# Tokenizer: q and k made transposed with a VectorE shuffle, softmax divided behind AV; the feed-forward's base sum moved to ScalarE

## The chip, the cores and the metric

The kernel runs on one core of one Trainium2 chip, in one launch. The metric is the device time of the launch in microseconds; the median of three runs of the kernel before is 1238.95 us (1238.89 to 1240.37).

## What is computed

The reference is a small vision tower in float32. The input is 2 images of 64 x 64 tokens with 256 channels. Cut to what matters here:

```python
# tokenizer: attention in windows of 8 x 8 = 64 tokens, 8 heads of 32
qkv = xw @ qkv_w.T + qkv_b
q, k = _rope2(q), _rope2(k)              # r1 = x1 cos - x2 sin, r2 = x1 sin + x2 cos on pairs of channels
attn = softmax(q * hd**-0.5 @ k.T)
h = (attn @ v) @ proj_w.T + proj_b       # rows put back in image order
h = concat([cls_tok, h])
# layer 0
h = h + attention(layernorm(h))          # encoders, phasors, retrieval: not touched
n = layernorm(h)
w = n @ wr + br
sel = top 2047 of 4097 rows by w
h = h + n;  h[sel] = h[sel] + w[sel] * (gelu(n[sel] @ w1 + b1) @ w2 + b2)
```

## The kernel before, in words

The program runs stages one after another, each a block in which all engines run their own lists of instructions and meet at its end: tokenizer, a normaliser, encoders, phasors, retrieval, router, feed-forward. Engines wait for each other through semaphores, and the order within each engine is written out by hand. Float32 products with full precision are made of three products of "high" and "low" halves (`product`, lines 76 to 80: its matmuls all have the lines L78, L79 and L80); ScalarE copies the high half, and VectorE or GpSimd subtracts it to get the low half. Some other products go in plain float32, each recorded as two matmuls.

**Tokenizer.** The work is tiled in 64 pairs of windows (128 tokens, a pair is called a chunk below). In step s every engine works on several chunks at different lags: steps 0 to 15 are unrolled, 40 steps are a loop with 8 steps in its body, and the rest is unrolled again, up to step 72. TensorE's step is: transposes of the rotated q and k of chunk s-1 (L210, into a bank); q and k of chunk s as 128 tokens x 512 channels (six matmuls of 512 columns at L78 to L80, then one with the bias at L223); v of the chunk (six matmuls of 256 columns); the output projection of chunk s-7 (L251); AV of chunk s-3 (L258, 16 small products); the scores of chunk s-1 (L265, 16 small products); transposes of the probabilities of chunk s-2 (L274). VectorE: row sums of the exponentials (L284) and their reciprocals, 8 a row (L287); the two rotation products (L292, and L296 in two halves by even and odd channels); the row maximum of the scores (L303) and its subtraction (L306); copies of AV from the bank into image order (L314); statistics of finished rows (L319). GpSimd: the projection's bias (L382), the division of the probabilities by their sums (L385), the sum of the two rotation parts (L390), the low half of the next x tile (L372). ScalarE: the copy of transposed q and k (L415), the exponential (L418), the high half of x (L408), four copies of v (L427), copies of the projection (L431) and of the transposed probabilities (L435). At the stage's end GpSimd subtracts the low halves of the encoders' weights (L396).

**Feed-forward.** 4096 slots of gathered rows (the 2047 of each image and one filler each) are done in 8 units of 4 x 128. TensorE: the first layer in 8 pieces of 128 hidden channels (six matmuls of 512 columns each), the transposes of the next unit's rows (L1583), the second layer in four parts (a bias matmul, L1604, and 24 matmuls of 256 columns each). The second layer's first part waits piece by piece for the low half of the hidden activations (`hid_split`), which VectorE makes in `low_hid` (L1498). VectorE does pieces 0 to 3, then the next unit's `normalise` (L1480, followed by the weights' products with accumulation, L1484), then pieces 4 to 7, then the low half of the next unit's transposed rows (L1492), statistics and the results (L1507). GpSimd gathers (L1423) and scatters (L1435) rows and adds the gathered rows to the normalised ones (L1429).

Two lines of the order in the feed-forward's `unit` on VectorE:

```python
low_hid(u, range(FC // 2))
if exists(u + 1): normalise(u + 1, 1 - m)
low_hid(u, range(FC // 2, FC))
```

Of the kernel before, what the change touches and what calls it, by code (L numbers as in the profile page):

```python
# [15 lines left out]
P = 128  # L16
# [6 lines left out]
UNIT = 4  # L23
# [11 lines left out]
C_SIN = C_COS + HD  # L35
C_TRI = C_SIN + HD
# [46 lines left out]
def tokenizer(nc, g, a):  # L83

    with ExitStack() as ctx:
        sb = lambda name, shape, dt=F32: ctx.enter_context(nc.sbuf_tensor(name, shape, dt))
        sem = lambda name: ctx.enter_context(nc.semaphore(name))
        early = g["early"]  # L90
        wqkv_hl, wproj, xt, x_loaded = g["wqkv_hl"], g["wproj"], g["xt"], g["x_loaded"]
        enc_w = [early(n, m) for n, m in ((KC, NHID * P), (KC, DIM))]
        x_t, enc_hl = a["x_t"], (g["enc_w1"], g["enc_wv"])
        xt_hl = sb("xt_hl", [P, 2, 2, KC, P], F32R)
        rope_c, rope_s, qk_rot = (early(1, 2 * DIM)[:, 0] for _ in range(3))
        qk_t = early(4, P)
        v_half = early(UNIT, 2 * P).rearrange("p j (w n) -> p j w n", w=2)
        probs = early(2, HEADS * WTOK).rearrange("p j (h n) -> p j h n", h=HEADS)
        wide_qk, column, columns_wide = early(1, 2 * DIM)[:, 0], early(1, 2 * KC)[:, 0], early(2 * KC, P)
        smax = sb("smax", [P, HEADS])  # L100
        ssum = sb("ssum", [P, HEADS])
        sinv = sb("sinv", [P, HEADS])
        p_t = sb("p_t", [P, 4, 2, WTOK])
        o_t = early(2, KC * UTOK).rearrange("p e (k n) -> p e k n", k=KC)

        enc_loaded, enc_high = sem("enc_loaded"), sem("enc_high")
        x_high, x_split = sem("x_high"), sem("x_split")
        w_loaded, w_high, w_split = [sem(f"w_loaded{k}") for k in range(KC)], sem("w_high"), sem("w_split")
        const_loaded, qkb_loaded, qkb_high, qkb_step, ones_ready = sem("const_loaded"), sem("qkb_loaded"), sem("qkb_high"), sem("qkb_step"), sem("ones_ready")
        shift_loaded, columns_ready, wide_ready = sem("shift_loaded"), sem("columns_ready"), sem("wide_ready")  # L110
        late_loaded, cls_loaded, scalars_step, arguments_ready = sem("late_loaded"), sem("cls_loaded"), sem("scalars_step"), sem("arguments_ready")
        qk_ready, v_ready, tq_ready, sc_ready = sem("qk_ready"), sem("v_ready"), sem("tq_ready"), sem("sc_ready")
        pt_ready = sem("pt_ready")
        rope_done, rope_added, v_copied, qkt_copied = sem("rope_done"), sem("rope_added"), sem("v_copied"), sem("qkt_copied")
        max_done, sub_done, exp_done, sum_done = sem("max_done"), sem("sub_done"), sem("exp_done"), sem("sum_done")
        inv_done = sem("inv_done")
        p_ready, pt_copied, out_copied = sem("p_ready"), sem("pt_copied"), sem("out_copied")
        h_copied, h_shifted = sem("h_copied"), sem("h_shifted")

        ps_qk, ps_vh, ps_tq, ps_pt = g["bank"][0:4]  # L120
# [3 lines left out]
        ps_av = [head_bank[c][:, P:2 * P] for c in range(KC)]  # L124
        ps_wide = [head_bank[c][:, DIM:2 * DIM] for c in range(2)]
# [3 lines left out]
        cos = const[:, C_COS:C_COS + HD]  # L129
        sin = const[:, C_SIN:C_SIN + HD]  # L130
        ones_r, bias_qk, wide_proj = g["ones_r"], g["bias_qk"], g["wide_proj"]
        LAST, PROJ, SHIFT, STAT = NPAIR, 7, 8, 9
        WIDE, SCALARS = 4, 12
# [4 lines left out]
        def steps(eng, step):  # L138

            TURN = 2 * UNIT  # L140
# [8 lines left out]
        def next_x(s, i, split):  # L149

            if not isinstance(s, int) or s + 1 < LAST:
                split(s + 1, (i + 1) % (2 * UNIT))

        def o_rows(c, i):

            pair, e = i % UNIT, i // UNIT
            return o_t[:, e, c, :].rearrange("p (r w n) -> p w r n", r=WIN, w=WIN)[:, 2 * pair:2 * pair + 2]

        with nc.Block() as block:
            @block.sync  # L160
            def _(sp):
# [3 lines left out]
                def row(dst, i, n, loaded):  # L165
                    sp.dma_start(dst, a["bias"][i:i + n].rearrange("(o r) d -> o (r d)", o=1).to_broadcast([P, n * DIM])).then_inc(loaded, 16)
                first_x(0)
                for k in range(KC):
                    sp.dma_start(wqkv[:, k], a["qkv_w"][k * P:(k + 1) * P, :]).then_inc(w_loaded[k], 16)
                row(wide_qk, 0, 2, qkb_loaded)  # L170
                sp.dma_start(const[:, 0:C_TRI], a["const"][:, 0:C_TRI]).then_inc(const_loaded, 16)
                for j in range(1, UNIT):
                    first_x(j)

# [6 lines left out]
                row(wide[:, W_OUT, :], 5, 1, shift_loaded)  # L181
                for w, name in zip((*enc_w, g["enc_w2"]), ("enc_w1", "enc_wv", "enc_w2")):
# [10 lines left out]
                with sp.Fori(1, NUNIT) as u:  # L193
                    for j in range(UNIT):

                        sp.wait_ge(x_split, u * UNIT + j - 3)
                        sp.dma_start(xt[:, j, :, :], x_t[:, bass.ds(u, 1), j * P:(j + 1) * P]
                                     .rearrange("(k p) a n -> p k (a n)", p=P)).then_inc(x_loaded[j], 16)

            @block.tensor  # L200
            def _(pe):
                def step(s, i):
                    j = i % UNIT
                    if live(s, 1):
                        pe.wait_ge(rope_added, s)
                        if isinstance(s, int) and s == 1:
                            pe.wait_ge(const_loaded, 16)
                        after(pe, qkt_copied, s - 1)
                        for c in range(4):
                            t = nc.tensor.transpose(ps_tq[:, c * P:(c + 1) * P], qk_rot[:, c * P:(c + 1) * P], ident)  # L210
# [1575 lines left out]
```

## Time and profile before

| | |
|---|---|
| Median of three runs | 1238.95 us |
| The profiled execution | 1239.53 us, its span 1237.7 us, so 1.8 us lie around the span |
| Busy share of the span | TensorE 87%, VectorE 59%, ScalarE 49%, GpSimd 37% |
| Mean granted TensorE clock | 0.928 of full speed |
| Tokenizer | 0 to 386.9 us of the span |
| Feed-forward | 993 us to the end |

A busy share tells what an engine did on average over stages with different limits; for a change in one stage the waits and the order of the work in that stage have to be read. A matmul's duration overlaps the next one's, so the cost of a group of matmuls is the distance from its first start to the next group's start.

### The profile page before, as it was taken

How to read it: one execution, taken by the hardware profiler on the slowest of the kernel's cores; microseconds unless marked ns; L12 is line 12 of the kernel's file. 1: busy time of each engine (PE TensorE's matmuls, PEld its weight loads, DVE VectorE, ACT ScalarE, POOL GpSimd, SP SyncE). 2: the span in 40 equal slices, each digit the busy share in tenths (PEclk: the TensorE clock that was granted, in tenths of full speed). 3: DMA queues.
4: the chain of work that ended last, by engine and by line, in shares of the span. 5: the costliest groups of instructions: out<-in, count | busy, mean ns of one | idle time of the engine just before them, and what ended most of it. 6: DMA issues, size and time to landing. Idle time of an engine off the chain costs nothing. (4 is left out here: it accounts for less than half of the span.)

```text
span 1237.7 us, 31105 instructions
## 1 busy us (share of the span) xinstructions
PE 1073.8 (87%) x10951; PEld 915.7 (74%) x10951; DVE 731.9 (59%) x1967; ACT 608.5 (49%) x1409; POOL 456.3 (37%) x773
## 2 busy tenths in 40 slices
PE   6999999999985999999999189999981149899996
PEld 4777777777764999999999167788771138888885
DVE  5678777777772432222221658888888845565442
ACT  4665656656553445454544434444447325544432
POOL 3566666666653111111110033333530043333421
PEclk9999999999997999999999679999995559989998
DMA  5100000000000000000000001012105211111100
GB/s 168 28 24 28 23 25 25 21 25 22 26 3 1 1 1 0 0 0 0 0 0 1 8 1 52 34 66 88 51 35 187 102 51 35 35 35 34 43 19 25
DMA packets 43546, 40.93 MB, mean 33 GB/s; under 512 B 4788, under 2 KB 40408, under 8 KB 43480
## 3 DMA queue, kind: packets, MB, share of 16 engines
q1 hardware_dynamic: 40408, 31.66, 7.9%
q0 software_dynamic: 3072, 8.39, 2.1%
q8 instruction: 41, 0.67, 0.2%
q14 instruction: 25, 0.20, 0.1%
HBM read 19.07 MB, written 20.98 MB: 32 GB/s over the span
## 5 line engine op out<-in xcount | busy, mean ns | idle before, releaser
L615 DVE TENSOR_TENSOR xn_t<-bank,xn_t 128x512 fp32r<-128x512 f32 (+1 forms) x33 | 22.6, 683 | 197.4 <-ACT xn_t L660 197.4
L674 ACT ACTIVATE hid<-bank,enc_b 128x256 f32<-128x256 f32 (+1 forms) x231 | 109.1, 472 | 58.8 <-PE bank L80 58.8
L78 PE MATMUL bank<-xn_t,enc_w 128*128 128x256 f32 (+1 forms) x462 | 132.9, 288 | 1.5 <-DVE xn_t L615 1.5
L427 ACT ACTIVATE V<-bank 64x128 f32<-64x128 f32 x256 | 69.4, 271 | 131.3 <-PE bank L251 117.6
L80 PE MATMUL bank<-xn_t,enc_w 128*128 128x256 f32 (+1 forms) x462 | 129.2, 280 | 0.0
L79 PE MATMUL bank<-xn_t,enc_w 128*128 128x256 f32 (+1 forms) x462 | 129.1, 279 | 0.0
L651 POOL TENSOR_TENSOR h<-h,bias_wide 128x512 f32 (+2 forms) x33 | 42.1, 1274 | 235.8 <-DVE xn L608 235.8
L385 POOL TENSOR_TENSOR V<-V,sinv 128x512 f32<-128x512 f32 x64 | 66.7, 1043 | 105.8 <-DVE sinv L287 105.8
L78 PE MATMUL bank<-wqkv_hl,xt_hl 128*128 128x512 f32 (+1 forms) x256 | 94.3, 368 | 8.7 <-DVE wqkv_hl L333 7.0
L78 PEld LDWEIGHTS bank<-xn_t,enc_w 128*128 128x128 f32 x462 | 87.7, 190 | 7.4 <-issue 5.5
L390 POOL TENSOR_TENSOR V<-V 128x512 f32<-128x512 f32 x64 | 81.2, 1269 | 27.1 <-DVE V L296 27.1
L78 PE MATMUL bank<-ffn_hl,ffn_hid 128*128 128x256 f32 x256 | 78.7, 307 | 11.4 <-DVE ffn_hid L1498 11.4
L79 PE MATMUL bank<-wqkv_hl,xt_hl 128*128 128x512 f32 (+1 forms) x256 | 87.8, 343 | 0.0
L80 PEld LDWEIGHTS bank<-xn_t,enc_w 128*128 128x128 f32 x462 | 87.7, 190 | 0.0
L79 PEld LDWEIGHTS bank<-xn_t,enc_w 128*128 128x128 f32 x462 | 87.6, 190 | 0.0
L80 PE MATMUL bank<-wqkv_hl,xt_hl 128*128 128x512 f32 (+1 forms) x256 | 87.5, 342 | 0.0
L303 DVE TENSOR_REDUCE smax<-bank 128x8 f32<-128x512 f32 x64 | 44.3, 691 | 58.3 <-PE bank L265 58.2
L980 POOL TENSOR_TENSOR kq<-trig,gg 128x40 f32 (+1 forms) x65 | 16.4, 252 | 163.4 <-PE bank L1018 119.5
L79 PE MATMUL bank<-ffn_hl,ffn_hid 128*128 128x256 f32 x256 | 76.0, 297 | 0.0
L80 PE MATMUL bank<-ffn_hl,ffn_hid 128*128 128x256 f32 x256 | 75.8, 296 | 0.0
L1435 POOL DMA_INDIRECT out<-f_res,idx x32 | 31.8, 995 | 115.6 <-DVE f_res L1507 110.7
L251 PE MATMUL bank<-V 128*128 128x256 f32 x256 | 67.5, 386 | 5.2 <-DVE V L314 2.8
(316 smaller groups left out, 3155.2 us busy)
## 6 DMA issues: line engine op xcount, KB each, us to landing
V<-in_x_t SPq DMA_DIRECT2D x64, 128.0 KB, 2.2
rows<-h SPq DMA_DIRECT2D x16, 512.0 KB
out<-h SPq DMA_DIRECT2D x16, 512.0 KB
ffn_raw<-in_ffn_w SPq DMA_DIRECT2D x2, 1024.0 KB, 8.1
V<-in_enc_w SPq DMA_DIRECT2D x1, 896.0 KB, 6.9
V<-in_qkv_w SPq DMA_DIRECT2D x2, 384.0 KB, 3.9
f_h<-rows,idx POOLq DMA_INDIRECT x32, 2.8
out<-f_res,idx POOLq DMA_INDIRECT x32, 2.4
```

The source lines that it names most:

```text
L78: nc.tensor.matmul(out, lhs[HI], rhs[HI], start=start, stop=False)
L79: nc.tensor.matmul(out, lhs[HI], rhs[LO], start=False, stop=False)
L80: return nc.tensor.matmul(out, lhs[LO], rhs[HI], start=False, stop=stop)
L251: t = nc.tensor.matmul(ps_proj, o_t[:, (i - PROJ) // UNIT % 2, k, at:at + P], wproj[:, k, :], start=(k == 0), stop=(k == KC - 1))
L303: nc.vector.tensor_reduce(top, scores, AX_X, ALU.max).then_inc(max_done, 1)
L385: nc.gpsimd.tensor_tensor(probs[:, j % 2], probs[:, j % 2], sinv[:, :].unsqueeze(2).to_broadcast([P, HEADS, WTOK]), ALU.mult).then_inc(p_r ...
L390: nc.gpsimd.tensor_tensor(qk_rot, rope_c, rope_s, ALU.add).then_inc(rope_added, 1)
L427: t = nc.scalar.activation(v_half[c * WTOK:(c + 1) * WTOK, j, w, :], ps_v[w * WTOK:(w + 1) * WTOK, c * P:(c + 1) * P], ACT.Copy)
L615: nc.vector.tensor_tensor(xn_t[:, m, LO, :, 0:n], tokens(u, ps_t), high(xn_t[:, m, HI, :, 0:n]), ALU.subtract).then_inc(xt_split, 1)
L651: nc.gpsimd.tensor_tensor(rest, rest, wide[:, W_OUT, :].unsqueeze(1).to_broadcast([P, w, DIM]), ALU.add)
L674: nc.scalar.activation(hid[:, c, 0:n], ring[c % RING][:, 0:n], ACT.Gelu, bias=b1[:, c:c + 1]).then_inc(gelu_done, 1)
L1435: nc.gpsimd.indirect_dma_start(rows, bass.IndirectOffsetOnAxis(ap=places(u, i), axis=0), res[:, u % 2, i, :], None, bounds_check=last_row, ...
```

## The change

In the tokenizer q and k are made transposed: a weight piece of 128 channels is the stationary operand, and the 512 tokens of a unit of four chunks move past it, so that the four steps of a unit make the four pieces q0, q1, k0, k1 for all its tokens. The transposes L210, their copy L415 and the bias matmul L223 go away. The rotation is now along partitions: VectorE adds the bias and multiplies by the cosine in one operation, moves each partition's neighbour in with a shuffle, and adds and multiplies by the sine in another; GpSimd sums the two. The probabilities stay undivided: 16 small matmuls with ones give the row sums, spread over the head's 32 partitions; VectorE takes the reciprocal of all 128 x 256 of them and multiplies AV by it on the way out of the bank. L284, L287 and L385 go away. Lags are longer: scores 5 steps behind, transposed probabilities 6, AV 7, projection 11, statistics 13, so the last step is number 76. The input x is split five steps ahead, and the first product of a unit waits for all four tiles. In the feed-forward the base sum goes from GpSimd to ScalarE, as hc * (rstd + 1) - mean * rstd, `normalise` is done in pieces between the first low halves, and the weights' products (`weigh`) come behind `low_xt`.

```diff
-        LAST, PROJ, SHIFT, STAT = NPAIR, 7, 8, 9
+        SCORE, PT, AV, PROJ, SHIFT, STAT = 5, 6, 7, 11, 12, 13      # SPLIT = 5, WIDE 4 -> 2
@@ tensor @@
-                    if live(s, 1):
-                        pe.wait_ge(rope_added, s)
-                            t = nc.tensor.transpose(ps_tq[...], qk_rot[:, c * P:(c + 1) * P], ident)
+                    if live(s, AV) or live(s, SCORE):
+                        after(pe, sub_done, s - SCORE if live(s, SCORE) else LAST)
+                        after(pe, out_copied, s - AV if live(s, AV) or isinstance(s, int) and s < AV else LAST)
...
+                    if live(s, PT):
+                        pe.wait_ge(exp_done, p + 1)
+                            t = nc.tensor.transpose(ps_pt[...], probs[:, m % 2, 2 * c:2 * c + 2, :], ident)
+                    if live(s, AV):
...
+                        for w in range(2):
+                            for q in range(4):
+                                for c in range(KC):
+                                    t = nc.tensor.matmul(ps_sum[c][q * HD:(q + 1) * HD, w * WTOK:(w + 1) * WTOK],
+                                                         const[c * WTOK:(c + 1) * WTOK, C_ONES:C_ONES + HD],
+                                                         p_t[c * WTOK:(c + 1) * WTOK, m % 2, q, w, :], start=True, stop=True)
...
+                        if j == 0:
+                            pe.wait_ge(x_split, s + UNIT)
+                        after(pe, z_moved, s - 1)
+                            t = product(nc, ps_z[i % 2], parts(lambda e: wqkv_hl[:, e, k, j * P:(j + 1) * P]),
+                                        parts(lambda e: xt_hl[turn(i)][:, e, k, :]), k == 0, k == KC - 1)
-                        nc.tensor.matmul(ps_qk[:, :], ones_r[:, :], bias_qk[:, :], start=False, stop=True)
@@ vector @@
-                        nc.vector.tensor_reduce(ssum[:, :], probs[:, j % 2], AX_X, ALU.add)
-                        nc.vector.reciprocal(sinv[:, :], ssum[:, :])
+                        nc.vector.reciprocal(sinv[:, :, :], sums).then_inc(inv_done, 1)      # 128 x 256, from the banks
+                        dve.wait_ge(inv_done, s - AV + 1)
                         for c in range(KC):
-                            t = nc.vector.tensor_copy(o_rows(...), ps_av[c]...)
+                            t = nc.vector.tensor_tensor(o_rows(c, m), ps_av[c]..., sinv[:, c, :]..., ALU.mult)
+                        nc.vector.scalar_tensor_tensor(out=windows(rope_c[:, m]), in0=windows(ps_z[m]), scalar=qkb[:, 0, j:j + 1], in1=cos, op0=ALU.add, op1=ALU.mult)
+                        nc.vector.stream_shuffle(rope_s[:, m], ps_z[m], [lane ^ 1 for lane in range(32)]).then_inc(z_moved, 1)
+                        dve.wait_ge(z_moved, s + 1)
+                        nc.vector.scalar_tensor_tensor(out=windows(rope_s[:, m]), in0=windows(rope_s[:, m]), scalar=qkb[:, 1, j:j + 1], in1=sin, op0=ALU.add, op1=ALU.mult)
@@ gpsimd @@
-                        nc.gpsimd.tensor_tensor(probs[:, j % 2], probs[:, j % 2], sinv..., ALU.mult)
+                        nc.gpsimd.tensor_tensor(qk_t[:, turn(i), j], rope_c[:, m], rope_s[:, m], ALU.add)
@@ scalar @@
-                        nc.scalar.activation(qk_t[:, :, :], ps_tq..., ACT.Copy)
@@ sync: x of unit 1 is loaded before the encoders' weights; qkv_w comes in three pieces of 256 columns @@
@@ feed_forward, gpsimd @@
-                    nc.gpsimd.tensor_tensor(res[:, u % 2, :, :], hc[:, u % 2, :, :], xn[:, :, :], ALU.add)
@@ feed_forward, scalar, behind high_xt(u + 1) @@
+                    for i in range(UNIT):
+                        n = nc.scalar.activation(res[:, m, i, :], hc[:, m, i, :], ACT.Identity, bias=base_shift[:, i:i + 1], scale=base_scale[:, i:i + 1])
@@ feed_forward, vector, unit @@
-                    low_hid(u, range(FC // 2))
-                    if exists(u + 1): normalise(u + 1, 1 - m)
-                    low_hid(u, range(FC // 2, FC))
+                    for c in range(FC):
+                        low_hid(u, c)
+                        if exists(u + 1):
+                            if c == 0: scale(u + 1)
+                            elif c <= UNIT: normalise(u + 1, 1 - m, c - 1)
                     if exists(u + 1):
                         low_xt(u + 1)
+                        weigh(u + 1, 1 - m)
```

## Rows read from the trace of the kernel before

**Rows 1.** Busy time by engine, a stretch of the tokenizer's loop: PE, PEld, DVE, ACT, POOL; then clock, DMA share, GB/s.

```profile
217.00:248.00 31.00, 30.65 (x523) 23.23 (x522) 23.88 (x57) 19.27 (x53) 21.50 (x24) 1.00 0.07 21
```

**Rows 2.** Timeline of TensorE, one step: start us, us, engine, line, out<-in.

```profile
200.29 1.02 PE L251 MATMUL bank<-V 128*128 128x256 f32 x4
...
201.25 0.46 PE L258 MATMUL bank<-p_t,V 64*32 64x64 f32 x32
...
201.63 0.50 PE L265 MATMUL bank<-V 32*64 32x64 f32 x32
...
202.65 0.66 PE L210 MATMUL bank<-const,V 128*128 128x128 f32 x4
...
203.34 0.50 PE L78 MATMUL bank<-wqkv_hl,xt_hl 128*128 128x512 f32 x1
...
204.83 0.40 PE L223 MATMUL bank<-bias_qk,ones_r 128*128 128x512 f32 x1
...
205.07 0.28 PE L78 MATMUL bank<-wqkv_hl,xt_hl 128*128 128x256 f32 x1
```

**Rows 3.** Timeline of VectorE in the same step.

```profile
202.24 0.69 DVE L303 TENSOR_REDUCE smax<-bank 128x8 f32<-128x512 f32 x1 [0.99 <-PE bank L265]
...
202.97 0.69 DVE L306 TENSOR_TENSOR V<-bank,smax 128x512 f32<-128x512 f32 x1
...
203.57 0.48 DVE L314 COPY V<-bank 128x128 f32<-128x128 f32 x2
...
203.97 0.42 DVE L319 BATCH_NORM_STATS2 raw<-h  x1
```

**Rows 4.** Groups by line and form, VectorE, whole span: xcount | busy, mean ns | idle.

```profile
L287 DVE RECIPROCAL sinv<-ssum 128x8 f32<-128x8 f32 x64 | 13.0, 204 | 2.7
...
L573 DVE SCALAR_TENSOR_TENSOR post<-post 128x512 f32<-128x512 f32 x3 | 2.1, 689 | 0.1
...
L1475 DVE RECIPROCAL f_rstd<-f_std 128x4 f32<-128x4 f32 x8 | 1.4, 172 | 0.4 <-ACT f_std L1540 0.4
...
L497 DVE RECIPROCAL rstd<-var 128x65 f32<-128x65 f32 x1 | 0.6, 565 | 0.3 <-ACT var L502 0.3
...
L322 DVE COPY V<-V 128x512 f32<-128x512 f32 x1 | 0.5, 474 | 0.0
...
L592 DVE RECIPROCAL rpos<-posn 128x32 f32<-128x32 f32 x1 | 0.3, 339 | 0.0
```

**Rows 5.** Groups by line, GpSimd, 202.2 to 312.02 us.

```profile
L372 POOL TENSOR_TENSOR xt_hl<-V,xt_hl 128x256 fp32r<-128x256 f32 x20 | 14.5, 727 | 0.0
```

**Rows 6.** Timeline: the tokenizer's first product, first and last row maximum, and GpSimd's last work.

```profile
6.98 0.76 PE L78 MATMUL bank<-wqkv_hl,xt_hl 128*128 128x512 f32 x1 [6.98 <-DVE wqkv_hl L333]
...
18.94 0.69 DVE L303 TENSOR_REDUCE smax<-bank 128x8 f32<-128x512 f32 x1 [0.50 <-PE bank L265]
...
365.26 0.69 DVE L303 TENSOR_REDUCE smax<-bank 128x8 f32<-128x512 f32 x1 [0.89 <-PE bank L265]
...
381.74 3.96 POOL L396 TENSOR_TENSOR enc_w<-V,enc_w 128x1792 fp32r<-128x1792 f32 x1
```

**Rows 7.** Timeline of one unit of the feed-forward.

```profile
1094.97 0.40 PE L78 MATMUL bank<-f_xn_t,ffn_hl 128*128 128x512 f32 x1
...
1105.83 2.61 DVE L1484 SCALAR_TENSOR_TENSOR f_prod<-f_xn,th 128x256 f32<-128x256 f32 x1
...
1106.68 0.36 PE L1604 MATMUL bank<-bias_ffn,ones_r 128*128 128x256 f32 x1
...
1110.05 0.39 PE L78 MATMUL bank<-ffn_hl,ffn_hid 128*128 128x256 f32 x1 [1.58 <-DVE ffn_hid L1498]
...
1119.32 0.28 PE L1604 MATMUL bank<-bias_ffn,ones_r 128*128 128x256 f32 x1
...
1122.31 0.40 PE L78 MATMUL bank<-f_xn_t,ffn_hl 128*128 128x512 f32 x1
```

**Rows 8.** Busy time by engine, two microseconds behind that wait; columns as in rows 1.

```profile
1112.00:1114.00 2.00, 2.00 (x12) 2.00 (x11) 2.00 (x6) 0.00 (x0) 0.00 (x0) 0.50 0.00 0
```

More of the change, by code:

```diff
@@ L124, in tokenizer @@
         ps_av = [head_bank[c][:, P:2 * P] for c in range(KC)]
+        ps_sum = [head_bank[c][:, 2 * P:3 * P] for c in range(KC)]
+        sums = g["psum"][:, 4 * 512:6 * 512].rearrange("p (c z) -> p c z", c=KC)[:, :, 2 * P:3 * P]
         ps_wide = [head_bank[c][:, DIM:2 * DIM] for c in range(2)]
@@ L212, in step @@
[L212 to L223 removed]
+                    if isinstance(s, int) and s == SCORE:
+                        pe.wait_ge(wide_ready, 1)
+                        pe.wait_ge(late_loaded, 7 * 16)
@@ L224, in step @@
+                    if isinstance(s, int) and s == 0:
+                        pe.wait_ge(w_split, 2)
                     if live(s, 0) or live(s, PROJ):
                         after(pe, v_copied, s if live(s, 0) else LAST)
-                        if live(s, PROJ):
-                            after(pe, h_copied, s - PROJ)
-                        if live(s, 0):
-                            for k in range(KC):
-                                t = product(nc, ps_v, parts(lambda c: xt_hl[:, j % 2, c, k, :]),
-                                            parts(lambda c: wqkv_hl[:, c, k, 2 * DIM:3 * DIM]), k == 0, k == KC - 1)
@@ L232, in step @@
-                    if live(s, 1):
-                        pe.wait_ge(qkt_copied, s)
-                        after(pe, sub_done, s - 1)
-                    if live(s, 3):
-                        pe.wait_ge(pt_copied, s - 2)
-                        if not live(s, 0):
-                            pe.wait_ge(v_copied, s - 2)
-                    if live(s, 4) or live(s, PROJ):
-                        after(pe, out_copied, s - 3 if live(s, 4) else LAST)
+                        after(pe, h_copied, s - PROJ)
@@ new lines, in step @@
+                    if live(s, 0):
+                        for k in range(KC):
+                            t = product(nc, ps_v, parts(lambda e: x_part(i, e)[:, k, :]),
+                                        parts(lambda e: wqkv_hl[:, e, k, 2 * DIM:3 * DIM]), k == 0, k == KC - 1)
+                    if live(s, PROJ):
+                        m = i - PROJ
+                        if m % UNIT == 0:
+                            pe.wait_ge(out_copied, s - PROJ + UNIT)
+                        at = m % UNIT * P
+                        for k in range(KC):
+                            t = nc.tensor.matmul(ps_proj, o_t[:, turn(m), k, at:at + P], wproj[:, k, :], start=(k == 0), stop=(k == KC - 1))
@@ L1752 @@
         at += hidden
+    qkb = columns(i["tok_qkv_b"][:2 * DIM])
     arrays = {
```

399 lines of the change are left out of this document (203 added, 196 removed).

## The prediction

> **What bounds the kernel now.** I read the busy shares by stage first. In the tokenizer's loop TensorE is busy 30.65 of 31 us at a full clock, VectorE 23.88 [rows 1]. A busy TensorE need not be a limit, so the timeline of a step comes next. Its starts follow each other with no hole worth naming: projection 0.96 us, AV 0.38, scores 0.43, the transposes of probabilities 0.59, the transposes of q and k 0.69 (with a short wait for GpSimd at each end), q and k 1.49, bias 0.24, v 0.70 [rows 2]. That is 5.48. From the first row maximum to the last there are 63 steps in 346.3 us, 5.50 each [rows 6]. VectorE stands 0.99 us in every step, waiting for the scores [rows 3]. So TensorE's length is the step's length, and VectorE has about one microsecond to spare.
>
> In the feed-forward a unit lasts 27.34 us [rows 7]. TensorE waits 1.58 us for the low half of the hidden activations, goes on at the pace of VectorE, and runs for some microseconds at a granted clock of 0.50, which is the 1.2 GHz level [rows 7, 8]. What is late there is `low_hid` of pieces 4 to 7, behind `normalise` with its products. One of these took 2.61 us where the shape needs about 0.4: GpSimd was adding two tiles from SBUF, and a VectorE operation with two SBUF inputs stood until it was done [rows 7].
>
> **TensorE in the tokenizer.** Removed: the transposes of q and k with their waits (0.69) and the bias (0.24). Added: 16 products with ones, of the same shape as AV, at AV's 0.38 [rows 2]. Transposed q and k are the same six matmuls of 512 columns, v and projection stay. The work is 5.48 - 0.69 - 0.24 + 0.38 = 4.93 us. If nothing else came in, a step would lose 0.55.
>
> **VectorE in the tokenizer.** Here start-to-start distances count [rows 3]: an operation followed by a wait on itself costs its duration and 0.04 (L303 to L306, 0.73); a 512-element one with no such wait costs 0.60; the pair of 128-element copies 0.40; statistics 0.42. The step afterwards:
> - row maximum 0.73 and subtraction 0.60, as now;
> - the reciprocal of 128 x 256. The sizes shown are 4, 8, 32 and 65 elements (172, 204, 339, 565 ns) [rows 4]: from 8 to 65 that is 361 ns for 57, 6.3 ns an element, and 6.25 ns with 0.15 us fixed meets all of them. So 256 x 6.25 + 0.15 = 1.75, with the wait 1.79. Eight elements cost 0.20 today; this is the dear part of the change;
> - two multiplications out of the bank, 0.40 like the copies that they replace, at most 0.5;
> - bias and cosine, 0.60, by the 689 ns of a scalar_tensor_tensor of 512 [rows 4];
> - the shuffle, which no row shows. It is a 512-element operation from a bank: its nearest row for the source is L306 at 0.69, its nearest for a plain move is L322 at 0.474 from SBUF [rows 3, 4]. A bank source decides, I take 0.69, 0.73 with the wait; the ends are 0.47 and 1.3 (two passes);
> - bias and sine, 0.60; both inputs lie in SBUF, but GpSimd's sum, bias and x split (about 2.8 us) follow the previous rotation and are over by then, so no block as in [rows 7];
> - statistics 0.42.
>
> The sum is 5.87. Seven waits and the loop's turn cost something that these rows do not show singly; I take 6.0, ends 5.75 and 6.2. It is more than TensorE's 4.93, and more than the 5.50 of today: **the step becomes VectorE's**, 0.5 us longer, and TensorE gets a hole of one microsecond. The other circle, from AV's copy through transposes, AV, ones and scores (0.59 + 0.38 + 0.38 + 0.43) to VectorE's maximum, subtraction, reciprocal and multiplication (3.5) and two hand-overs of 0.1 to 0.2, is 5.6, just inside. The small products cannot start before `sub_done` and `out_copied`; behind that wait stand only the step's own matmuls, and ScalarE's copies of v have 2 us of room.
>
> GpSimd loses the division (1.0 us) and ScalarE the copy of q and k: nothing waits for either afterwards, so they count zero; both stay under 4 us of a 6 us step.
>
> **Head and tail.** Today the first product starts at 6.98 and the first row maximum at 18.94 [rows 6]. Afterwards the first product needs four x tiles split and not one; a split is 0.73 on GpSimd [rows 5] and the smaller weight piece comes earlier, so about 8.0. Then five steps of products, the first at half clock (4.4), four at 1.49 + 0.70, and the bias sums of `WIDE` with eight recorded matmuls (two projections, 1.9): 23.1, and the first maximum, in step 5, at 23.3. To steps 6 and 7: 3.5 and 4.2, the chain maximum, subtraction, exponential, transposes, scores. Steps 7 to 64: 57 at 6.0, less 0.4 in six of them with no statistics, 339.6. Steps 64 to 68 still have scores but no products: the circle of 5.6 to 5.7 holds, 22.8. The last maximum is at 393.4; allow 1.6 for the slow unrolled steps that the kernel before has too: 395.0, against 365.26 [rows 6]. From there to GpSimd's split of the encoders' weights it is 16.5 us today [rows 6]; two more reciprocals lie on that chain and the projections follow as now, 2 us more. The 5 us of that split stay where they are. The tokenizer ends 29.7 + 2 = **32 us later**.
>
> **Feed-forward.** With the pieces of `normalise` (0.35 each) between the low halves, which come one in 1.36 us (TensorE's pace for a piece: 11.71 less 0.8 for the turn, over 8) and cost VectorE 0.6 to 0.7, pieces 4 to 7 are no longer held up. The last of them is ready some 2 us after its product, where TensorE needs it only behind the turn, a bias and seven pieces of the first part (0.8 + 0.2 + 7 x 0.36 = 3.5). The next unit's rows are normalised behind piece 4, about when TensorE wants to turn them: that is tight. The unit is then TensorE's: first layer and turn 11.71, four parts at 2.99 [rows 7], 0.1: 23.8 against 27.34, 3.6 less. Seven units have a successor: 25 us. The clock no longer falls, which is in these 3.6. Before the first unit the cleared tile is gone and `low_xt` comes before the products with the weights: 1 us at most, I count 0.5. ScalarE's four additions (1.6 us) lie behind `high_xt`, with 7 us until its next gelu. The last unit is not changed. Together **25.5 us earlier**, ends 18 (the turn is late in every unit) and 27.
>
> **Sum.** The profiled execution has 1237.7 us of span and 1.8 around it, 1239.5, 0.6 above the median of the three runs. 1239.5 + 32 - 25.5 = **1246.0**. A difference of 0.2%, 2.5 us, is what a measurement of this kernel can tell from none.
>
> **Rivals.** Each 0.1 us of VectorE's step is worth 6 us (61 steps), and so the sign turns at a step of 5.89.
> - *The shuffle moves at the price of a plain copy* (0.474 [rows 4]) and the waits cost nothing: the step is 5.7, 61 x 0.3 = 18 less: 1228, faster. For it: a move does no arithmetic, and the plain sum is 5.87. Against: every VectorE row with a bank source shows one element in about 1.04 ns.
>  The Trainium skill, "VectorE: DVE Perf Modes", section on the perf-mode tier table, says that a shuffle has a 1x program only, about 2400 ns for 2048 elements. By that it is an estimate of 0.6 to 0.7, and this rival falls; no row here shows a shuffle.
> - *The reciprocal is dearer.* From 4 to 8 elements it rose by 8 ns an element [rows 4]; 0.20 + 248 x 8 = 2.19, the step is 6.43 and the time 1246 + 26 = 1272. Against: 32 and 65 elements lie on the cheaper line.
>  The same page, section "First, the fixed hardware budget", has the reciprocal as an iterative divide with a repeat count of 8. Read as eight VectorE cycles an element, that would be this rival; the 65-element row, at 565 ns, does not agree.
> - *TensorE sets the pace after all* because the reciprocal of many elements runs at one in 1 ns: step 5.0, 1246 - 61 = 1185. The 65-element row excludes nearly all of it.
> - *TensorE's clock falls.* It gets a hole of 1.1 us in each step, and after one of 1.58 it ran at 0.50 [rows 7, 8]. A stretch like that one loses some 2 us of which the hole takes 1.1; if every third step had one, 17 us more, 1263; in every step 1294. Against: the hole is a third shorter than 1.58 and the work around it isn't slowed by VectorE piece by piece.
> - *The feed-forward gains little*, since the turn or ScalarE's table loads take the place of the wait: 5 or 8 us saved rather than 25, 1264.
>
> **Chances.** Forecast 0.60 (slower 0.46, within 0.2% 0.09, faster 0.05, by the ends of its own terms); cheap shuffle 0.16 (mostly faster); dear reciprocal 0.10; clock 0.06; feed-forward 0.04; TensorE's pace 0.04. Faster 0.23, same 0.12, slower 0.65. The range takes in the cheap shuffle and the dear reciprocal: 1228 to 1272. Cases of both signs hold much of it; the forecast's own range is 1238 to 1256.
>
> **What would show it.** Row maxima 6.0 us apart with no idle time of VectorE before them; a reciprocal row of 128 x 256 at 1.75; a shuffle row at 0.69; TensorE waiting about 1 us a step for VectorE's multiplication; the tokenizer's end near 419. In the feed-forward units 23.8 apart with the clock at 1.00 and no wait for L1498's successor. Row maxima 4.9 to 5.0 apart, or a reciprocal under 1.6, would make it wrong; so would units still at 27.

## The result, and the profile after

The changed kernel takes **1260.6 us** (median of four runs, 1259.01 to 1261.69) against 1239.66 us for the kernel before (1238.89 to 1241.1): a ratio of 1.0167, 95% interval 1.0149 to 1.0184. That is 20.9 us slower, where 1246.0 was forecast. Its profiled execution took 1261.69 us with a span of 1259.9, against a span of 1237.7.

I read the two traces at the same three marks: the end of GpSimd's last work in the tokenizer, the first gather of the feed-forward, the end.

| | before | after | difference | forecast |
|---|---|---|---|---|
| tokenizer ends | 386.9 | 438.4 | +51.5 | +32 |
| from there to the first gather | 607.1 | 604.3 | -2.8 | 0 |
| first gather to the end of the span | 243.6 | 217.2 | -26.4 | -25.5 |

**A step of the tokenizer.** The timeline of VectorE over one step (start, us, engine, line) answers to [rows 3]; the maximum was L303 and is L313, the subtraction L316.

```profile
199.99 0.49 DVE L325 TENSOR_TENSOR V<-bank,sinv 128x128 f32<-128x128 f32 x2
200.40 0.74 DVE L333 SCALAR_TENSOR_TENSOR V<-bank,qkb,const 128x512 f32<-128x512 f32 x1
201.06 0.01 DVE L335 LOAD_MASK_SELECT V<-bank  x1
201.06 0.74 DVE L335 STREAM_SHUFFLE V<-bank 128x512 f32<-128x512 f32 x1
201.84 0.75 DVE L337 SCALAR_TENSOR_TENSOR V<-V,qkb,const 128x512 f32<-128x512 f32 x1
202.51 0.42 DVE L342 BATCH_NORM_STATS2 raw<-h  x1
202.85 0.68 DVE L313 TENSOR_REDUCE smax<-bank 128x8 f32<-128x512 f32 x1
203.56 0.69 DVE L316 TENSOR_TENSOR V<-bank,smax 128x512 f32<-128x512 f32 x1
204.17 1.75 DVE L322 RECIPROCAL sinv<-bank 128x256 f32<-128x256 f32 x1
205.95 0.49 DVE L325 TENSOR_TENSOR V<-bank,sinv 128x128 f32<-128x128 f32 x2
```

No idle time stands in brackets, and the list repeats after 205.95 - 199.99 = 5.96 us. VectorE is the bound. The reciprocal alone, absent before at this size [rows 4], is 1.75 of it. TensorE, in the same step, now waits; "issue" in brackets is time in which the profile shows nothing that it waits for. By the program it is VectorE's multiplication L325, which ends at 200.48, just before the transposes start. This answers to [rows 2].

```profile
200.58 0.63 PE L238 MATMUL bank<-const,V 128*128 128x128 f32 x4 [0.76 <-issue]
201.14 0.45 PE L245 MATMUL bank<-th,V 64*32 64x64 f32 x32
201.41 0.59 PE L251 MATMUL bank<-th,const 64*32 64x64 f32 x32
201.93 0.49 PE L261 MATMUL bank<-V 32*64 32x64 f32 x32
202.34 0.50 PE L78 MATMUL bank<-xt_hl,wqkv_hl 128*128 128x512 f32 x1
...
203.83 0.28 PE L78 MATMUL bank<-wqkv_hl,xt_hl 128*128 128x256 f32 x1
...
204.55 1.03 PE L291 MATMUL bank<-V 128*128 128x256 f32 x4
```

So far it is the forecast. What it lacks shows in the distances between row maxima. Most are 5.95 or 5.96, but at four places two in a row are long. The first such place, on VectorE:

```profile
130.69 0.67 DVE L313 TENSOR_REDUCE smax<-bank 128x8 f32<-128x512 f32 x1
...
138.73 0.69 DVE L313 TENSOR_REDUCE smax<-bank 128x8 f32<-128x512 f32 x1 [2.00 <-PE bank L261]
...
145.75 0.69 DVE L313 TENSOR_REDUCE smax<-bank 128x8 f32<-128x512 f32 x1 [0.89 <-PE bank L261]
```

8.04 and 7.02 us, where two steps take 11.91: 3.15 lost. VectorE waits for the scores, L261. TensorE at the same place:

```profile
135.34 0.36 PE L251 MATMUL bank<-th,const 64*32 64x64 f32 x5
137.30 0.67 PE L251 MATMUL bank<-th,const 64*32 64x64 f32 x27 [1.60 <-issue]
137.89 0.73 PE L261 MATMUL bank<-V 32*64 32x64 f32 x32
138.55 0.80 PE L78 MATMUL bank<-xt_hl,wqkv_hl 128*128 128x512 f32 x1
139.15 0.63 PE L79 MATMUL bank<-xt_hl,wqkv_hl 128*128 128x512 f32 x1
...
145.89 0.40 PE L79 MATMUL bank<-xt_hl,wqkv_hl 128*128 128x512 f32 x1
```

The hole of 1.60 us lies inside the sums with ones: 5 of 32 matmuls are done, 27 follow. No semaphore stands between them, so it isn't a wait of the program; that the engine's instructions came late is what this leaves, and the experiments test it. Behind the hole a matmul of 512 columns takes 0.63 us, one step later 0.40: the clock fell to its 1.2 GHz level and came back. The other three places, at 189.62, 240.68 and 292.07, look the same (8.04 and 7.17, 8.06 and 7.24, 8.31 and 7.14), with holes of 1.60, 1.32 and 1.87 us behind the fifth of the 32 matmuls. They are 51 us apart, which is the loop's turn of eight steps. The four together cost 61.0 - 8 x 5.955 = **13.4 us**. In the stretch of the loop, 125 to 340 us, the DMA queues show who else was at work; the rows are queue, kind, packets, MB, share:

```profile
q1 hardware_dynamic: 9248, 4.46, 7.2%
q8 instruction: 38, 0.62, 1.2%
```

The queue that brings instructions moved 38 packets; in the kernel before, over the same stretch, it moved 5. The busy time of a stretch with such a place in it, to be set against [rows 1], has the clock at 0.89, and no engine busy all the time:

```profile
217.00:248.00 31.00, 25.43 (x568) 20.14 (x567) 27.28 (x49) 13.44 (x39) 12.28 (x15) 0.89 0.08 24
```

**The feed-forward.** The first products of three successive units, timeline of TensorE, against 1094.97 and 1122.31 in [rows 7]:

```profile
1107.19 0.40 PE L78 MATMUL bank<-f_xn_t,ffn_hl 128*128 128x512 f32 x1
...
1154.66 0.40 PE L78 MATMUL bank<-f_xn_t,ffn_hl 128*128 128x512 f32 x1
```

Two units lie between them (one starts at 1130.93): 47.47, or 23.74 each, where it was 27.34. From 1130 to 1200, about three units, TensorE is busy all the time at a clock of 1.00.

### The profile page after: what moved, and what is told of

Read it like the earlier page. It is cut to its first block and busy times, and to the rows that moved or that the text cites. A ratio compares the mean times of both kernels' runs of the same rounds, so it can differ in the third digit from the quotient of the medians.

```text
span 1259.9 us, 34175 instructions
## 1 busy us (share of the span) xinstructions
PE 1048.0 (83%) x12679; PEld 906.0 (72%) x12679; DVE 819.5 (65%) x1980; ACT 597.4 (47%) x1377; POOL 371.5 (29%) x701
## 5 line engine op out<-in xcount | busy, mean ns | idle before, releaser
L322 DVE RECIPROCAL sinv<-bank 128x256 f32<-128x256 f32 x64 | 111.9, 1748 | 3.0 <-PE bank L251 3.0
L437 ACT ACTIVATE V<-V 128x512 f32<-128x512 f32 x64 | 40.4, 631 | 147.5 <-DVE V L316 147.5
L238 PE MATMUL bank<-const,V 128*128 128x128 f32 x256 | 41.3, 285 | 65.9 <-issue 38.9
L238 PEld LDWEIGHTS bank<-const,V 128*128 128x128 f32 x256 | 27.9, 143 | 88.1 <-issue 87.0
L291 PE MATMUL bank<-V 128*128 128x256 f32 x256 | 72.8, 410 | 3.1 <-ACT h L448 1.7
L1512 DVE TENSOR_TENSOR ffn_hid<-f_hid,ffn_hid 128x512 fp32r<-128x512 f32 x64 | 43.6, 692 | 45.4 <-ACT ffn_hid L1572 45.2
L78 PE MATMUL bank<-ffn_hl,ffn_hid 128*128 128x256 f32 x256 | 72.5, 283 | 0.0
L79 PE MATMUL bank<-ffn_hl,ffn_hid 128*128 128x256 f32 x256 | 72.4, 283 | 0.0
L80 PE MATMUL bank<-ffn_hl,ffn_hid 128*128 128x256 f32 x256 | 72.3, 282 | 0.0
L1057 PE MATMUL bank<-wout,y_t 128*128 128x256 f32 x260 | 68.0, 385 | 1.1 <-DVE h L1150 0.6
```

The source lines that it names most:

```text
L78: nc.tensor.matmul(out, lhs[HI], rhs[HI], start=start, stop=False)
L79: nc.tensor.matmul(out, lhs[HI], rhs[LO], start=False, stop=False)
L80: return nc.tensor.matmul(out, lhs[LO], rhs[HI], start=False, stop=stop)
L238: t = nc.tensor.transpose(ps_pt[:, c * P:(c + 1) * P], probs[:, m % 2, 2 * c:2 * c + 2, :], ident)
L291: t = nc.tensor.matmul(ps_proj, o_t[:, turn(m), k, at:at + P], wproj[:, k, :], start=(k == 0), stop=(k == KC - 1))
L322: nc.vector.reciprocal(sinv[:, :, :], sums).then_inc(inv_done, 1)
```

## The experiments

**1. The two halves of the change, one at a time.** One kernel has the old tokenizer and the new `feed_forward`; the other has them the other way round.

> The kernel before with the feed-forward of the change alone. My theory (the new order in the feed-forward takes its wait away, and the tokenizer has nothing to do with it): units 23.74 us apart, 26.5 us less than before, 1213. Rival (the feed-forward's gain belongs partly to what the tokenizer left in memory or to the machine's state): less than 20 us gained, above 1220.

> The changed tokenizer with the feed-forward of before. If the two parts add up: 1260.6 + 26.5 = 1287, steps of 5.96 us and one stall of about 3.3 us per loop turn. If they do not add up, the difference to 1287 is the interaction.

The feed-forward alone: 1215.3 us, ratio 0.9805 (0.9779 to 0.9831). The tokenizer alone: 1283.09, ratio 1.0344 (1.0315 to 1.0373). Against the 1240.5 of the kernel before on that chip this is -25.2 and +42.6, together +17.4, with the change itself at +20.9 (the tokenizer alone was expected at 1287). The parts are nearly independent; one is a clear gain and the other a clear loss. In the tokenizer alone the four turns are slow too, but not all alike: 8.11 and 7.18 at the first, 8.33 and 7.07 at the fourth, at the second and third a single long step (8.03, then 6.06; 7.31, then 6.06). So the 3.3 us a turn is a mean of one profile: here turns cost 1.5 to 3.5.

**2. The reciprocal made small.** Eight elements rather than 256; the divisors of the other columns are a constant 0.02, so this kernel doesn't divide by its row sums.

```diff
-nc.vector.reciprocal(sinv[:, :, :], sums).then_inc(inv_done, 1)
+nc.vector.reciprocal(sinv[:, :, 0:4], sums[:, :, 0:4]).then_inc(inv_done, 1)
```

> The changed kernel with a reciprocal of 128 x 8 instead of 128 x 256; the divisors of the other columns are a constant, so the softmax is not divided rightly there. Theory (the 1.75 us reciprocal paces the step): steps fall from 5.96 to TensorE's 4.95, 61 steps of 1.0 less, about 1200; the stalls at the loop's turn stay if they are instruction fetch (about 2 us each, five of them), 1200 to 1205. Rival (TensorE's clock falls because of the hole that the long reciprocal leaves): the stalls at the turn go too, 1185 to 1190. Second rival (the circle from VectorE's multiplication through transposes, AV, ones and scores paces the step): steps of 5.5, 1232.

1190.29 us, ratio 0.9612 (0.9563 to 0.966), 10 to 15 under what the theory gave. Steps are 4.80 apart and VectorE waits for TensorE's scores again: the 5.96 was the reciprocal's doing, as forecast, and TensorE's 4.93 was sized within 0.13. The time lies where the first rival had it, but its condition does not hold: the long steps at the four turns (four, not five) stay and are longer (9.93 and 6.22 at the first), and the instruction queue moved 45 packets from 125 to 340 us. TensorE has no hole of its own in a step here, so the hole isn't what makes the stall: the rival "TensorE's clock falls", as I had put it, has the wrong cause.

**3. Every step written out, no loop.**

```diff
-            for s in range(2 * TURN):
-                step(s, s % TURN)
-            with eng.Fori(2, LAST // TURN - 1) as r:
-                for i in range(TURN):
-                    step(r * TURN + i, i)
-            for s in range(LAST - TURN, LAST + STAT):
+            for s in range(LAST + STAT):
                 step(s, s % TURN)
```

> The changed kernel with all 77 steps of the tokenizer written out instead of a loop of 8 steps. Theory (TensorE waits for its instructions each time the loop turns, five times, 2 us and then 1.2 us at half clock): straight code is fetched ahead, the steps are 5.96 throughout, 16 us less, 1244. Rival (the clock falls and the stalls come from the holes in TensorE's work, wherever the code is): 1260 as it is. Third (new code is always fetched late, as once at 70 us): a stall every few steps, 1260 to 1275.

1253.84 us, ratio 1.0111 (1.0059 to 1.0163). All steps of the former loop are 5.95 or 5.96; the last row maximum comes at 400.28 rather than 414.00, 13.7 earlier, which is the 13.4 worked out above. From 125 to 340 us the instruction queue moved 34 packets here, nearly as many as in the loop with its stalls. So it isn't the amount of code that is brought which stops TensorE, but the turn.

The tokenizer ends at 428.5, only 9.9 earlier, and the whole gained 6.8 rather than 17. Most of what is missing lies behind the last maximum, where the projections that are left run alone on TensorE. Two of them here, then two in the changed kernel:

```profile
417.53 2.05 PE L286 MATMUL bank<-V 128*128 128x256 f32 x4 [0.57 <-ACT h L443]
420.14 2.04 PE L286 MATMUL bank<-V 128*128 128x256 f32 x4 [0.57 <-ACT h L443]
```

```profile
429.28 1.10 PE L291 MATMUL bank<-V 128*128 128x256 f32 x4 [0.56 <-ACT h L448]
430.95 1.10 PE L291 MATMUL bank<-V 128*128 128x256 f32 x4 [0.56 <-ACT h L448]
```

In the 18 us before GpSimd's last work the granted clock was 0.50 here and 0.78 in the changed kernel, and the way from the last maximum to that work took 23.1 us rather than 19.2. That is the 3.8 between 13.7 and 9.9. What puts the clock at one level or the other in this stretch no run shows.

**4. The loop kept, its body shortened.** The sums with ones take both windows in one matmul of 128 columns, 8 rather than 16 of them. A recorded step has 100 matmuls on TensorE, not 116; the kernel before has 89.

```diff
-for w in range(2):
-    for q in range(4):
-        for c in range(KC):
-            t = nc.tensor.matmul(ps_sum[c][q * HD:(q + 1) * HD, w * WTOK:(w + 1) * WTOK], ones..., p_t[..., q, w, :])
+for q in range(4):
+    for c in range(KC):
+        t = nc.tensor.matmul(ps_sum[c][q * HD:(q + 1) * HD, :], ones..., p_t[..., q, :, :])
```

> The changed kernel with the row sums in 8 matmuls of 128 columns rather than 16 of 64: per step 100 recorded matmuls and as many weight loads, where the changed kernel has 116 and the kernel before 89. VectorE's work is the same, so the steps stay at 5.96. Theory (a loop body that is too long for what TensorE keeps of its code is fetched anew at each turn): if 100 is short enough the five stalls go, 1244 to 1248; if not, they stay and the time is 1258 to 1260. Rival (TensorE's number of small products sets the step): steps shorter than 5.9, under 1240.

1250.7 us, ratio 1.0073 (1.0048 to 1.0099). VectorE's work is the same, and steps are 5.95 to 5.96; at a turn they are 6.04 and 6.05. The last maximum is 13.0 us earlier than in the changed kernel, the tokenizer ends at 427.5, 10.9 earlier (its last projections ran partly at the lower clock, 0.69 in the same 18 us), and the time is 3 to 7 us over the 1244 to 1248 expected. The same stretch of the DMA queues, and the window that had a clock of 0.89:

```profile
q8 instruction: 4, 0.07, 0.1%
```

```profile
217.00:248.00 31.00, 25.33 (x503) 19.32 (x501) 30.27 (x52) 15.01 (x42) 13.61 (x16) 1.00 0.07 21
```

TensorE still stands idle in each step, 0.93 to 1.12 us, and its clock doesn't fall. The stall went with 16 matmuls of the body, and with it 34 of the 38 packets: that fits instructions that are fetched anew at each turn when the body is too long. As the edit also changes TensorE's work, the next experiment leaves the work alone.

**5. A long body in both kernels.** The loop has two passes of sixteen steps rather than five of eight, and so a single turn, at step 32.

```diff
-            with eng.Fori(2, LAST // TURN - 1) as r:
-                for i in range(TURN):
-                    step(r * TURN + i, i)
-            for s in range(LAST - TURN, LAST + STAT):
+            with eng.Fori(1, 3) as r:
+                for i in range(2 * TURN):
+                    step(r * (2 * TURN) + i, i % TURN)
+            for s in range(6 * TURN, LAST + STAT):
```

> The kernel before, with nothing changed but the loop of the tokenizer: two passes of sixteen steps in place of five passes of eight, steps 0 to 15 and 48 on written out. If a turn of the loop is dear because TensorE's list for one body is too long to be kept (sixteen steps of 89 recorded matmuls, 1424, where eight steps of 116, 928, stalled and eight of 100, 800, did not), then the single turn left, at step 32, shows a stall of 1.5 to 2 us in front of TensorE's instructions and one or two slow steps: the row maxima around it lie 7.5 to 10 us apart rather than 5.50, the instruction queue moves over 0.4 MB in the loop, and the kernel is 2 to 5 us slower than before, 1242 to 1246. If the stall is bound to the new kernel's own work (its hole on TensorE, the shuffle, the order), nothing happens: 5.50 at every step, within 1 us of before.

> The changed kernel with the same edit. Of its four turns with a stall (at steps 24, 32, 40 and 48) only the one at 32 is left: the other three places show 5.95, the tokenizer ends some 9 to 10 us earlier than 438.4, at 428 to 430, and the whole is 1250 to 1253. If the stall came every eight steps for another reason than the turn (the x of a unit, the image's end, the weights), four pairs of slow steps remain and the time is the 1260 of the changed kernel.

In the kernel before, which has no such stall of its own, the turn now has one. Timeline of TensorE at that place:

```profile
185.65 0.66 PE L274 MATMUL bank<-const,V 128*128 128x128 f32 x4
191.09 1.11 PE L210 MATMUL bank<-const,V 128*128 128x128 f32 x4 [4.79 <-issue]
191.85 0.77 PE L78 MATMUL bank<-wqkv_hl,xt_hl 128*128 128x512 f32 x1
192.43 0.63 PE L79 MATMUL bank<-wqkv_hl,xt_hl 128*128 128x512 f32 x1
```

GpSimd's sum, for which these transposes wait in the program, had ended at 186.19, so it doesn't explain the hole. The row maxima around it are 12.31 us apart, all others of the loop 5.47 to 5.52 but for the two that follow (5.03, 5.86), and the instruction queue moved 32 packets from 100 to 330 us (7 before). The turns of eight steps in the kernel before, which this edit takes away, cost 0.25 each (5.74 for 5.49). In the changed kernel only the turn at step 32 is left, with 8.99 and 6.95; where the turns at 24, 40 and 48 were it is 5.95 to 5.96 (6.08 at most in the whole loop otherwise), and the tokenizer ends at 428.7, 9.7 earlier, for which 9 to 10 was expected. That the stall goes where the turn goes, in both kernels, and that the old kernel gets one with nothing changed but its loop, settles what makes it.

The times follow less well. The changed kernel with the long body takes 1255.28, ratio 1.01 (1.0079 to 1.0122): 5.3 less than the changed kernel, a little short of the 7.5 to 10 expected. The kernel before with it takes 1240.62, ratio 1.0001 (0.9984 to 1.0018), where 2 to 5 more was expected; its profiled execution was the longest of twelve, 1249.85. So I profiled it again.

> The kernel before with the long body, profiled a second time. Its first profiled execution took 1249.85 us where the median of twelve was 1240.62, with one hole of 4.79 us at the loop's turn. If the hole there is a fixed price of fetching the body anew, it is 4.8 us again; if it depends on when the fetch is answered, it is another length, and one near the median of the twelve, 1238 to 1242 us, would show 0 to 2 us and a step of 5.5 to 8 us in place of 12.31.

```profile
186.88 0.66 PE L274 MATMUL bank<-const,V 128*128 128x128 f32 x4
190.93 0.91 PE L210 MATMUL bank<-const,V 128*128 128x128 f32 x4 [3.39 <-issue]
```

This execution took 1241.59, the kernel before beside it 1240.32. The hole is 3.39 us, the step 10.22, both longer than I expected, and the tokenizer ends at 390.9, 4.0 later than in the profile of before; 2.8 of that came back up to the first gather. The hole's length varies between executions, but it was there both times. Why the median of twelve shows nothing of it stays open, and how long the hole is in the executions that weren't profiled no run shows. The stages between the tokenizer and the first gather, which no kernel here changes, took 599.9 to 609.4 us in the profiles of all kernels, a spread larger than one stall.

**6. The scalars moved.** In step 12 VectorE computes a few small scalars, L374 to L383, 2.9 us in a row. In the kernel before they fall in its idle time, and take 1.2; now they lengthen the step to 8.58, where the steps around it, which have no statistics yet, take 5.66. Two of the operations grew most, L375 from 0.23 to 1.29 and L380 from 0.17 to 0.55: now GpSimd adds two SBUF tiles beside them, where it stood idle before. Here they move to step 74, in the kernel of experiment 3.

```diff
-        WIDE, SCALARS = 2, 12
+        WIDE, SCALARS = 2, 74
```

> The changed kernel, written out, with VectorE's preparation of the scalars in step 74 rather than step 12. Theory (VectorE has no spare time in step 12 any more, so its 2.6 us there are paid in full; in step 74 it waits anyway): 2.6 us less than the written-out one, 1251. Rival (they are covered either way): no difference, 1254.

1248.28 us, ratio 1.0063 (1.0039 to 1.0086), against 1253.84 for experiment 3. The step is 5.66 and the last maximum 3.1 us earlier. The two times alone don't show the gain, since their intervals overlap; the step does. The tokenizer's end came 7.7 us earlier (420.85 against 428.54). The other 4.6 are the last projections again: they take 1.10 each here, with the clock at 0.90 in the 18 us before GpSimd's last work, and 2.05 at 0.50 in experiment 3. They are no gain of the scalars.

**7. Each part that pays, without the dear one.** q and k stay transposed and shuffled; the softmax is divided as before the change: VectorE's row sum and a reciprocal of eight, then GpSimd's product, and no products with ones.

```diff
+nc.vector.tensor_reduce(ssum[:, :], probs[:, m % 2], AX_X, ALU.add)
+nc.vector.reciprocal(sinv[:, :], ssum[:, :]).then_inc(inv_done, 1)
+nc.gpsimd.tensor_tensor(probs[:, k], probs[:, k], sinv..., ALU.mult)
-nc.vector.reciprocal(sinv[:, :, :], sums)          # 128 x 256
-t = nc.vector.tensor_tensor(o_rows(c, m), ps_av[c]..., sinv[:, c, :]..., ALU.mult)
+t = nc.vector.tensor_copy(o_rows(c, m), ps_av[c]...)
```

> The changed kernel, transposed q and k kept, but the softmax divided as before: row sums of 128 x 8 on VectorE, their reciprocal of 8 elements, the product on GpSimd, no matmuls with ones, lags one step longer from the transposes on. Theory (VectorE's step is the sum of its operations): 5.95 - 1.79 + 0.72 + 0.16 = 5.04, TensorE 4.55, so steps of 5.0, 60 x 0.95 = 57 less; per step 84 recorded matmuls, fewer than before, so no stalls at the turn, 15 less: 1188. Rival (GpSimd, with 3.8 us of work, blocks VectorE's operation with two SBUF inputs): steps of 5.5 to 6, 1215 to 1245. Second rival (the stalls at the turn come from something else and stay): 1203.

**1174.39 us**, ratio 0.9461 (0.9429 to 0.9493): faster than both kernels, and 14 under the 1188 expected. The tokenizer ends at 353.4, 33.5 before the kernel before and 85.0 before the changed one. Of the 66.5 us that the whole gains on the kernel before, some 7 come from stages that the edit doesn't touch (599.9 us from the tokenizer's end to the first gather, 607.1 before), within their spread. The timeline of VectorE shows where the step went:

```profile
201.83 0.67 DVE L307 TENSOR_REDUCE ssum<-V 128x8 f32<-128x512 f32 x1
202.53 0.20 DVE L310 RECIPROCAL sinv<-ssum 128x8 f32<-128x8 f32 x1
202.65 0.67 DVE L316 TENSOR_REDUCE smax<-bank 128x8 f32<-128x512 f32 x1
```

Sum and reciprocal take 0.82 of VectorE's time, in place of 1.78 for the reciprocal of 256. Steps are 4.94 to 4.98, 5.03 at a turn (5.11 at the first): 84 matmuls a step, and 9 packets of instructions from 125 to 340 us. VectorE still sets the pace, since from 217 to 248 us TensorE is busy 28.84 of 31 us and VectorE 30.26.

The same kernel with no loop, and with the scalars late:

> As the one before, with the tokenizer's steps written out. Theory: with a short loop body there is nothing to gain from it, 1188 within 2 us of the looped one (a loop's turn cost 0.25 us in the kernel before). Rival (a loop's turn costs whatever its length): 10 us less than the looped one.

> The version that divides the probabilities early, with the scalars' work on VectorE moved from step 12 to step 74, behind the last row maxima. The scalars cost one step 2.6 us while VectorE paces, so the tokenizer ends 1.5 to 2.6 us earlier than 353.4: 351 to 352, the whole 1172 against 1174. If the moved work lies on the drain's chain instead, the end does not move, or comes later.

Written out: 1180.34, ratio 0.9489 (0.945 to 0.9528). The tokenizer ends at 353.75 as with the loop, since a body of 84 had nothing to gain. The first gather is 9.8 us later than with the loop, so the 6 us in the time lie in the stages that the edit doesn't touch; why is open. With the scalars late: 1174.29, ratio 0.9452 (0.9428 to 0.9476). The tokenizer ends 4.1 us earlier, at 349.3, for 1.5 to 2.6 expected, but the first gather comes only 0.5 earlier, and the time doesn't differ from 1174.39.

## Why the prediction was right and wrong

- **The bound: right.** The step is VectorE's, 5.95 to 5.96 where I took 6.0, and TensorE waits 0.76 to 1.08 in it. The group rows of VectorE in the loop, against [rows 3, 4]:

```profile
L322 DVE RECIPROCAL sinv<-bank 128x256 f32<-128x256 f32 x24 | 41.9, 1747 | 0.0
L333 DVE SCALAR_TENSOR_TENSOR V<-bank,qkb,const 128x512 f32<-128x512 f32 x25 | 18.6, 742 | 0.0
L335 DVE STREAM_SHUFFLE V<-bank 128x512 f32<-128x512 f32 x25 | 18.5, 742 | 0.0
```

- **The reciprocal: right**, 1.747 us for 1.75, by the line through 8 to 65 elements. "The reciprocal is dearer" falls. The Trainium skill, "VectorE: DVE Perf Modes", section "First, the fixed hardware budget", read as eight cycles an element, would have made it more; the row decides against that reading.
- **The shuffle: slightly low**, 0.74 for 0.69, and the two operations of three inputs 0.74 and 0.75 for 0.69. "The shuffle at the price of a plain copy" falls. By the tier table of the same page it was to be 0.6 to 0.7, which the row roughly bears out. Start to start, the product with the cosine took 0.66 and that with the sine 0.67, where I counted 0.60, the shuffle 0.78 for 0.73, and the statistics 0.34 for 0.42. These make nearly all of the 0.09 by which the step exceeds the 5.87 of the sum.
- **TensorE's new products: low, and hidden.** The sums cost 0.52 from start to start (201.41 to 201.93), not AV's 0.38, while AV itself now takes 0.27. VectorE covers it.
- **The step that failed: the allowance for the loop's turn**, in "Seven waits and the loop's turn cost something", 0.13 a step that I took for 6.0. That is 7.4 us in 57 steps. An ordinary step needed 0.09 of it; a turn cost 3.3 on the mean. The loop's body grew from 89 to 116 recorded matmuls a step, I counted only their time on the engine, and four turns cost 13.4 us, which experiments 3, 4 and 5 take away by the turn and by the length of the body. No rival had it: my clock rival had a fall behind the hole of each step, while the clock fell behind four holes of another kind.
- **Steps 7 to 64, uncovered work: missed.** The scalars of step 12 cost 2.9 us (8.58 for 5.66; my expectation for experiment 6 took 2.6). I had given VectorE's idle microsecond away without asking what else lived in it.
- **The head: 2.9 short.** The first row maximum is at 26.23, not 23.3. The second step of products took 4.0 us rather than 2.2: its first four matmuls still ran at the lower clock, 0.63 each, and it waited 0.81 for ScalarE. Other steps of the head were a little shorter than forecast, and the products end 1.1 late. The rest lies behind them:

```profile
25.04 0.49 PE L261 MATMUL bank<-V 32*64 32x64 f32 x32 [0.72 <-POOL V L410]
```

The first scores wait for GpSimd's sum, and VectorE comes to the maximum only when it has rotated the step's own piece; I had let it follow the products by 0.2.
- **The last four steps with scores: 2.6 short.** They took 25.4 for 22.8. The circle of 5.6 to 5.7 would hold at the full clock, but without products TensorE waits some 2 us a step for VectorE's multiplication and works in part at the 1.2 GHz level (four transposes in 1.09 rather than 0.63), where a step is 6.67. The 1.6 allowed for slow unrolled steps covers most of it, by luck, since it was meant for something else.
- Together the last maximum is 19.0 late: 13.4 for the turns, 2.9 for the scalars, 2.9 for the head and 1.0 for the last steps, less 1.2 because the ordinary steps were a little shorter than 6.0. The chain behind it is 24.4 for 21.7 before, 2.7 longer where I took 2.
- **The feed-forward: right**, units of 23.74 for 23.8, 26.4 saved for 25.5, the clock at 1.00, as experiment 1 bears out by itself with 25.2. "The feed-forward gains little" falls.
- **The sum.** 15.7 us too low in the span: 19.5 in the tokenizer, less 2.8 and 0.9 behind it. The sign held, and the range too, but by luck: it was drawn for a cheap shuffle and a dear reciprocal, and nothing in it stood for the turns.

What the instruction fetch is made of, the runs show only in part: 116 recorded matmuls in each of eight steps (928) stalled at every turn, 100 (800), 89 (712) and 84 (672) did not (0.1 to 0.25 us a turn), 89 in each of sixteen (1424) did. The Trainium skill, "Runtime: NRT & Kernel Launch", section "Instruction fetch mechanics", says that TensorE's instruction memory holds 2048 instructions, filled in blocks of 256, and that a taken branch whose target lies outside the current window of two pages has to wait for a fetch. With a weight load beside each matmul, an estimate is 1856 instructions and the waits for the body that stalled, 1600 for the longest that didn't. The wait at a far turn agrees; the two pages don't for TensorE, since the body of 100 a step turned four times with 4 packets brought from 125 to 340 us. Where between the two bodies it turns no run shows. The same section says that kernels prefer full unrolling where possible: experiment 3 gained by it, the kernel of experiment 7, whose loop fits, did not.

## What to carry to other kernels

When a change makes an engine the bound, list everything that this engine does in the stage, the small work of one step too: all of it is on the path now. Count the instructions of a loop's body as well as their time: here 16% more matmuls than in a body that fitted cost a stall at every turn, and putting two in one gave it back. And an idea can be good in one part and bad in another: the kernel of experiment 7, with transposed q and k alone, ends the tokenizer 33 us before the kernel before, and the division behind AV cost 85 us there: some 1.0 a step through one reciprocal of 256 elements where eight had done, and the turns on top.

## What the runs showed of the hardware

- A reciprocal on VectorE costs 6.2 ns an element from a bank as well: 1.75 us for 256.
- Behind the holes of 1.32 to 1.87 us at the changed kernel's four turns TensorE's clock was at the 1.2 GHz level for most of a step; holes of 0.76 to 1.12 in every step left it at 1.00. A hole of that size doesn't always do it: behind 1.60 at the fourth turn of experiment 2, and behind 1.32 at the third turn of the tokenizer alone, 512 columns still took 0.39 to 0.40.
- The same last projections, four recorded matmuls each, took 1.10 in some kernels and 2.05 in others, at a granted clock of 0.78 to 0.90 and 0.50 in the last 18 us: 3.8 to 4.6 us between kernels whose work there is the same.
- A turn of a loop whose body is too long stopped TensorE for 1.3 to 1.9 us in the changed kernel, in the middle of a run of matmuls with no wait between them, and for 3.4 and 4.8 us in two executions of the kernel before with a body of sixteen steps. Written out, as much code came (34 packets for 38) with no such hole.
- Two small VectorE operations took 1.29 and 0.55 us beside GpSimd sums of two SBUF tiles, and 0.23 and 0.17 where GpSimd was idle; those of one element beside them kept their 0.14.
